# A two-hop graph layer with a routed feed-forward: edge comparison in PSUM, landings awaited by SyncE, other order of late columns, gate weights in token rows

**Trace summary.** One profiled execution on the slowest core, in us unless ns is written; L12 is line 12 of the kernel. 1 busy time (PEld: TensorE's weight loads), 2 busy tenths in 40 slices (PEclk: granted clock), 3 DMA queues, 4 the chain that ended last, 5 costly groups with the idle time before them and its releaser, 6 DMA issues.

```text
span 3374.0 us, 35934 instructions
## 1 busy us (share of the span) xinstructions
PE 2775.6 (82%) x11030; PEld 1934.5 (57%) x11030; DVE 1287.1 (38%) x3274; ACT 322.2 (10%) x933; POOL 1910.7 (57%) x1835
## 2 busy tenths in 40 slices
PE   3886677557789888999999999999888876999950
PEld 1474555344556555565555555444777765999950
DVE  7665333234253433444443333300232242222148
ACT  2500000000000000000000000000111122333321
POOL 4777777676777766777777777771012122232210
PEclk9998888778899899999999999999999986999985
DMA  9494555766888888865555552223444428888864
GB/s 299 101 330 149 168 171 166 291 242 241 299 314 301 303 306 305 286 196 181 168 172 181 174 153 82 89 87 107 112 124 118 131 77 255 248 248 248 247 193 139
DMA packets 487402, 675.07 MB, mean 200 GB/s; under 512 B 87501, under 2 KB 393403, under 8 KB 483980
## 3 DMA queue, kind: packets, MB, share of 16 engines
q1 hardware_dynamic: 226738, 367.66, 34.3%
q10 hardware_dynamic: 198378, 276.49, 24.1%
q0 software_dynamic: 62096, 28.61, 3.4%
HBM read 476.24 MB, written 303.66 MB: 231 GB/s over the span
## 4 chain that ended last, share of the span: by engine, by line
PE 71%; DMA 10%; issue 8%; DVE 6%; DVEq 2%; ACT 1%; POOL 0%; SPq 0%; ACTq 0%; POOLq 0%
PE row L1215 29%; PE row L1218 12%; DMA room<-adj 9%; PE col L1228 7%; PE col L1243 6%; PE row L1327 6%; PE col L1336 6%; PE row L1178 2%; ACT room L723 1%; PE turn L1318 1%; PE turn L1263 1%; DMA slot_in<-room,pos_t 1%; PE row L1272 0%; DVE G L983 0%; DVE room L1156 0%
## 5 line engine op out<-in xcount | busy, mean ns | idle before, releaser
L609 POOL DMA_INDIRECT adj<-tot_all,idx_all x1612 | 1693.8, 1051 | 599.5 <-issue 486.0
L1215 PE MATMUL row<-room 128*128 128x512 f32 x2352 | 1058.7, 611 | 251.6 <-issue 244.7
L1215 PEld LDWEIGHTS row<-room 128*128 128x128 f32 x2352 | 458.1, 196 | 828.4 <-issue 819.6
L1218 PE MATMUL row<-room 128*128 128x256 f32 x2450 | 541.2, 381 | 5.0 <-DMA room<-adj 5.0
L1218 PEld LDWEIGHTS row<-room 128*128 128x128 f32 x2450 | 468.5, 191 | 91.9 <-issue 29.2
L972 DVE TENSOR_TENSOR room<-row,room 128x256 f32<-128x256 f32 x49 | 20.8, 424 | 1050.7 <-PE row L1218 1034.3
L1228 PE MATMUL col<-room 128*128 128x256 f32 x1294 | 309.8, 398 | 53.4 <-DMA room<-adj 44.7
L624 POOL DMA_INDIRECT slot_in<-room,pos_t x98 | 95.1, 970 | 421.4 <-DVE pos_t L1065 398.8
L1228 PEld LDWEIGHTS col<-room 128*128 128x128 f32 x1294 | 255.1, 199 | 104.0 <-DMA room<-adj 53.8
L983 DVE TENSOR_TENSOR G<-col,G 128x512 f32<-128x512 f32 x191 | 131.8, 690 | 477.8 <-PE col L1228 242.3
L630 POOL DMA_INDIRECT moe_out<-room x113 | 120.4, 1066 | 321.7 <-DVE room L1128 317.6
(11 more groups left out here) (156 smaller groups left out, 1532.7 us busy)
## 6 DMA issues: line engine op xcount, KB each, us to landing
room<-adj SPq DMA_DIRECT2D x396, 448.0 KB, 6.5
adj<-zeros ACTq DMA_DIRECT2D x45, 3136.0 KB, 20.3
slot_in<-blank ACTq DMA_DIRECT2D x16, 6425.0 KB
room<-in_L_ffn_w SPq DMA_DIRECT2D x113, 512.0 KB, 4.4
room<-adj SPq DMA_DIRECT2D x168, 256.0 KB, 8.7
adj<-tot_all,idx_all POOLq DMA_INDIRECT x1612
room<-slot_in SPq DMA_DIRECT2D x113, 128.5 KB, 2.7
room<-in_L_ffn_b SPq DMA_DIRECT2D x113, 128.0 KB, 4.0
```

The costliest lines, as they stand in the source:

```text
L609: pool.indirect_dma_start(adj[:, :], bass.IndirectOffsetOnAxis(ap=idx_all[:, col:col + 1], axis=0), tot_all[:, col:col + 1], None).then_in ...
L1215: last = pe.matmul(row_bank[w % 2][:, :].rearrange("p (h d) -> p h d", h=2), block_, YZ[:, :, s, :], start=(s == 0), stop=(s == W - 1))
L1218: last = pe.matmul(row_bank[w % 2][:, D:2 * D], block_, YZ[:, 1, s, :], start=(s == 0), stop=(s == W - 1))
```

**Starting point.**

| what | before |
|---|---|
| median of 3 executions | 3368.83 us (3367.0 to 3379.01) |
| profiled execution's own time, span | 3375.97 us, 3374.0 us |
| TensorE busy (matmul) | 2775.6 us, 82% |
| GpSimd busy | 1910.7 us, 57% |
| VectorE busy | 1287.1 us, 38% |
| share of the chain that ended last: PE, DMA, issue, VectorE | 71%, 10%, 8%, 6% |

**Computes.**

```python
def spmm(edge_src, edge_dst, edge_val, h):
    return jax.ops.segment_sum(edge_val[:, None] * h[edge_src], edge_dst, num_segments=6250)

def _L0_gnn_ref(x, edge_src, edge_dst, edge_val, W, bias):
    h = x
    output = jnp.zeros((6250, 256), dtype=x.dtype)
    for k in range(2):
        h = spmm(edge_src, edge_dst, edge_val, h)
        output = output + h @ W[k]
    return output + bias

def _L0_ffn_ref(x, gate_w, gate_b, w1, b1, w2, b2, gamma, beta):
    topk_vals, topk_idx = jax.lax.top_k(x @ gate_w + gate_b, 2)
    topk_w = jax.nn.softmax(topk_vals, axis=-1)
    h = jax.nn.relu(jnp.einsum('bsh,ehf->bsef', x, w1) + b1)
    expert_out = jnp.einsum('bsef,efh->bseh', h, w2) + b2
    sel = jnp.take_along_axis(expert_out, topk_idx[:, :, :, None], axis=2)
    y = x + jnp.sum(topk_w[..., None] * sel, axis=2)
    mu, var = jnp.mean(y, axis=-1, keepdims=True), jnp.var(y, axis=-1, keepdims=True)
    return (y - mu) / jnp.sqrt(var + 1e-05) * gamma + beta
x = x + _L0_gnn_ref(_layernorm(x, axis=-1), src, dst, edge_weight, L0_gnn_W, L0_gnn_bias)
x = x + _L0_ffn_ref(_layernorm(x, axis=-1)[None], ...)[0]
```

**Modification.** VectorE's comparison of edges writes to PSUM and reads one operand there, in sub-chunks of 17 edge columns where there were 11, with 60 neighbours where there were 62 on either side. GpSimd no longer waits for the previous window's scatters to land inside each window; SyncE waits on their semaphores, and GpSimd only on those of two windows earlier. The plan of columns has other constants. The late pairs are taken from both ends in turn, and the token work between them is placed otherwise. The second expert matrix is loaded during the late columns. Each token row carries its gate weight as one more element; the expert steps multiply by it, and the last stage adds the two rows with identity matmuls on TensorE, in other group sizes.

```diff
-TWIN = 62
-SUB = 11
+TWIN = 60
+SUB = 17
+FIRST_SUB = 6
+CB = 3
...
-POOL_US = 1.36
+POOL_US = 1.265
+POOL_T0 = 28.0
+LANDING = 12.0
+LATE = 24.0
...
-    free = 130.0
+    free = 178.0
...
-        ready = 30.0 + POOL_US * chunk_at(w + 1) + 10.0
+        ready = POOL_T0 + POOL_US * chunk_at(w + 1) + LANDING
...
-        until = 30.0 + POOL_US * (chunk_at(w + 2) if w + 2 < W else COLS) + 10.0
+        until = POOL_T0 + POOL_US * (chunk_at(w + 2) if w + 2 < W else COLS) + LANDING + LATE
...
+ORDER = [a for k in range(PAIRS // 2) for a in (PAIRS - 1 - k, k)] + [PAIRS // 2]
...
-ROW = D + 1
+ROW = D + 2
...
-FG = 4
-FGS = [(i, min(FG, W - 1 - i)) for i in range(0, W - 1, FG)] + [(W - 1, 1)]
+FG = 6
+SIZES = [2, 4, 6, 6, 6, 6, 6, 6, 4, 2]
+FGS = [(sum(SIZES[:k]), n) for k, n in enumerate(SIZES)]
+FGS.insert(2, (W - 1, 1))
...
+        mine_bank = bank("mine")
+        eq = ctx.enter_context(nc.psum_tensor("eq", [P, 1024], F32))
+        turn, small = eq[:, 0:512], eq[:, 512:1024]
+        mix_bank = [[row_bank[0], row_bank[1], col_bank[0]], [col_bank[1], col_bank[2], mine_bank]]
+        def mix_at(g, m, r):
+            return mix_bank[g % 2][m // 2][0:r, (m % 2) * D:(m % 2 + 1) * D]
...
-                sp.wait_ge(built, w + 1)
+                sp.wait_ge(put[w % 4], 16 * puts_through(w, 4))
...
+            for i, a in enumerate(ORDER):
                 for v, s0, s1 in last_pieces(a):
                     slot, arrived = next_slot()
                     sp.dma_start(slot[:, 0:(s1 - s0) * P], piece_of(v, s0, s1)).then_inc(arrived, 16)
+                if i == 0:
+                    sp.wait_ge(a_used, W * (W // PIECE) + sum(len(jobs) for jobs in COLUMNS))
+                if i < X // 2:
+                    sp.dma_start(w2_sb[:, 2 * i * FH:2 * (i + 1) * FH, :], w2[2 * i:2 * i + 2].rearrange("e (k p) d -> p (e k) d", p=P)).then_inc(w2_in, 16)
...
+                    if c >= 2:
+                        pool.wait_ge(put[(c - 2) % 4], 16 * puts_through(c - 2, 4))
+                    sub_at = {j: n for n, (j, m) in enumerate(subs_of(c))}
                     for j in range(chunk_cols(c)):
                         col = chunk_at(c) + j
-                        if j % SUB == 0:
-                            pool.wait_ge(deduped, subs_before(c) + j // SUB + 1)
+                        if j in sub_at:
+                            pool.wait_ge(deduped, subs_before(c) + sub_at[j] + 1)
                         pool.indirect_dma_start(adj[:, :], bass.IndirectOffsetOnAxis(ap=idx_all[:, col:col + 1], axis=0),
                                                 tot_all[:, col:col + 1], None).then_inc(put[c % 4], 16)
-                        if j == 3 and c > 0:
-                            pool.wait_ge(put[(c - 1) % 4], 16 * puts_through(c - 1, 4))
-                            pool.engine_nop().then_inc(built, 1)
...
+                for k, signal in enumerate((tok_t, tok_copied)):
+                    for m in range(n):
+                        last = act.activation(tt[i % 3][0:r, m, k, 0:D], G[0:r, 2 * ORDER[i] + m, :], ACT.Identity,
                                               scale=tok_small[i % 2][0:r, 4, m:m + 1], bias=tok_small[i % 2][0:r, 5, m:m + 1])
-                last.then_inc(tok_t, 1)
+                    last.then_inc(signal, 1)
...
+            def tok_raise(i):
+                r, n = tok_shape(i)
+                act.wait_ge(tok_chosen, i + 1)
+                act.activation(gaps[0:r, 2 * i:2 * i + n], gaps[0:r, 2 * i:2 * i + n], ACT.Exp).then_inc(tok_raised, 1)
...
-            def final_weigh(g):
-                i, n = FGS[g]
-                r = LASTR if i == W - 1 else P
-                act.wait_ge(m_in[g % FR], 32 * (g // FR + 1))
-                for m in range(n):
-                    last = act.activation(y_a[g % FR][0:r, m, :], y_a[g % FR][0:r, m, :], ACT.Identity, scale=weights_1[0:r, i + m:i + m + 1])
-                last.then_inc(weighed, 1)
...
+                dve.tensor_copy(mine_bank[:, 0:n], key[:, own])
...
-                    mine = over(key[:, :], TWIN + j, [[1, m], [0, TWIN]])
+                    mine = over(mine_bank[:, :], j, [[1, m], [0, TWIN]])
                     same = eq[:, 0:m * TWIN].rearrange("p (j k) -> p j k", k=TWIN)
                     dve.drain()
                     dve.tensor_tensor(same, mine, over(key[:, :], TWIN + j + 1, [[1, m], [1, TWIN]]), ALU.is_equal)
...
+                dve.wait_ge(tok_raised, i + 1)
+                dve.tensor_scalar(den[0:r, 0:n], gaps[0:r, 2 * i:2 * i + n], 1.0, None, ALU.add)
...
+                dve.reciprocal(rows[:, :, 0, D + 1], den[0:r, 0:n])
...
             for i in range(PAIRS + 2):
                 if i < PAIRS:
                     tok_measure(i, q + i)
-                    tok_scale(i)
+                if i >= 2:
+                    tok_place(i - 2)
                 if 1 <= i <= PAIRS:
                     tok_choose(i - 1)
                 if i == PAIRS:
                     dve.drain()
                     dve.memset(done[:], 0.0).then_inc(counted, 1)
-                if i >= 2:
-                    tok_place(i - 2)
...
+                dve.tensor_scalar(xb[s % 2], xb[s % 2], x8[:, D + 1:D + 2], None, ALU.mult)
...
-                dve.tensor_tensor(ys[u], col_bank[s % 2][:, 0:D], xb[s % 2], ALU.add).then_inc(ys_kept, 1)
+                dve.scalar_tensor_tensor(out=ys[u], in0=col_bank[s % 2][:, 0:D], scalar=x8[:, D + 1:D + 2], in1=xb[s % 2],
+                                         op0=ALU.mult, op1=ALU.add).then_inc(ys_kept, 1)
...
+                dve.wait_ge(mixed, g + 1)
                 for m in range(n):
-                    dve.scalar_tensor_tensor(out=y_b[u][0:r, m, :], in0=y_b[u][0:r, m, :], scalar=weights_2[0:r, i + m:i + m + 1],
-                                             in1=y_a[u][0:r, m, :], op0=ALU.mult, op1=ALU.add)
+                    dve.bn_stats(stats[0:r, m, :], mix_at(g, m, r))
...
+                    last = dve.scalar_tensor_tensor(out=z_t[g % 2][0:r, m, :], in0=mix_at(g, m, r), scalar=mv[0:r, m, 0:1],
+                                                    in1=gamma_sb[0:r, :], op0=ALU.subtract, op1=ALU.mult)
+                    if m == n - 1:
+                        last.then_inc(mix_used, 1)
...
+            def sum_last(q, a, between):
+                wait(pe, col_kept, q - CB + 1)
                 pe.wait_ge(y_kept, W)
                 first = dict(last_blocks(a))
                 cuts = last_pieces(a)
                 for m, (v, s0, s1) in enumerate(cuts):
-                    if m > 0 and others:
-                        others.pop(0)()
                     slot = next_slot()
                     n = v - 2 * a
                     for s in range(s0, s1):
-                        last = pe.matmul(col_bank[q % 4][:, n * D:(n + 1) * D], slot[:, (s - s0) * P:(s - s0 + 1) * P], YZ[:, 0, s, :],
+                        last = pe.matmul(col_bank[q % CB][:, n * D:(n + 1) * D], slot[:, (s - s0) * P:(s - s0 + 1) * P], yz(s)[:, 0, :],
                                          start=(s == first[v]), stop=(s == W - 1))
                     last.then_inc(a_used, 1)
-                for other in others:
-                    other()
+                    if m == 0 and between >= 0:
+                        gate(between)
...
             pe.wait_ge(params_in, 96)
             for i in range(PAIRS + 2):
-                others = []
+                if i < PAIRS:
+                    sum_last(q + i, ORDER[i], i - 2)
+                else:
+                    gate(i - 2)
                 if 1 <= i <= PAIRS:
-                    others.append(lambda: turn_t(i - 1))
-                if 2 <= i:
-                    others.append(lambda: rank(i - 2))
-                if 1 <= i <= PAIRS:
-                    others.append(lambda: gate(i - 1))
-                if i < PAIRS:
-                    sum_last(q + i, i, others)
-                else:
-                    for other in others:
-                        other()
+                    turn_t(i - 1)
+                if i >= 2:
+                    rank(i - 2)
...
+            for g, (i, n) in enumerate(FGS):
+                u, r = g % FR, (LASTR if i == W - 1 else P)
+                pe.wait_ge(m_in[u], 32 * (g // FR + 1))
+                wait(pe, mix_used, g - 1)
+                for m in range(n):
+                    pe.matmul(mix_at(g, m, r), ident[0:r, 0:r], y_a[u][0:r, m, :], start=True, stop=False)
+                    last = pe.matmul(mix_at(g, m, r), ident[0:r, 0:r], y_b[u][0:r, m, :], start=False, stop=True)
+                last.then_inc(mixed, 1)
```

More of the change, by code:

```diff
@@ L34 @@
 ZS = 6
-assert COLS * P >= NE and FIRST % SUB == 0 and LC % SUB == 0
+assert COLS * P >= NE and SUB * TWIN <= 1024
 def chunk_at(c):
@@ L46, in subs_of @@
 def subs_of(c):
-    return [(j, min(SUB, chunk_cols(c) - j)) for j in range(0, chunk_cols(c), SUB)]
+    first = FIRST_SUB if c == 0 else 0
+    starts = ([0] if first else []) + list(range(first, chunk_cols(c), SUB)) + [chunk_cols(c)]
```

(105 more changed lines are left out.)

158 lines of the change are left out of this document (77 added, 81 removed).

**Estimate beforehand.** GpSimd's scatter pace was taken to bound the build until about 1,340 us, TensorE the rows after it and the expert steps. 3,369 - 130 (rows) - 30 (tail) - 20 (last stage) = 3,189 us; predicted 3,185, range 3,130 to 3,255.

**After the run.** The kernel now needs 6.6% less time.

The changed kernel takes 3153.64 us (median of 4 executions, 3152.31 to 3155.07) where the kernel before, run beside it, takes 3373.92 us: ratio 0.9344, 95% interval 0.9314 to 0.9374. The profiled execution took 3153.9 us with a span of 3152.0 us, 222.0 us less than before.

What follows compares the result with a forecast made beforehand.

Steps and rivals of the forecast that it cites:

- The rows: forecast 130 us earlier: Build of the matrix: of a GpSimd gain of 110 to 160 us, 130 reaches the rows' end, before at 2,370 us.
- The step from GpSimd's pace to its first 900 scatters: Build: at some 1.29 us a scatter, about the first 900 are through 110 to 160 us earlier.
- The next step: Rows after the first 900 scatters: TensorE is busy without pause on the same work, so 130 us reaches their end.
- a term that the sum put at nothing: Plan of columns: about 50 blocks more go from the rows to the late columns; no time counted for it.
- the 1,340 us of the forecast: Build: until about 1,340 us TensorE is fed by the build of the matrix, at the pace set by GpSimd.
- The forecast's guess that DMA, at 86% busy: Build: DMA engines already 86% busy at 303 GB/s, so part of the rows' gain may be lost there.
- only change place: Late columns: they take about 50 blocks more, which the rows get rid of; no gain counted but the tail.
- The case in which the forecast saw a slower kernel: DMA holds the build at its old pace, 25 late pairs each stall TensorE 5 us: about 3,430 us; slower: chance 0.02.
- The tail: forecast 30 us off: Last late column to first expert matmul, read as 69 us: alternating long and short pairs and early weights save 30 us.
- The expert steps: forecast unchanged: Expert steps: they stay bound by TensorE and take the same time.
- The last stage: forecast 20 us less: Last stage of 124 us: VectorE's weighted sum of 20.5 us leaves it, TensorE may partly replace it; 20 us less.
- Its first wait: Last stage: VectorE's first wait shrinks; no size given.

**Why the prediction was right in direction and size, and where steps failed.**

**The main cause.** The kernel became 222 us faster in the profiled executions, and 120.5 us of it lie in the build of the matrix, whose end TensorE's rows follow: they end at 2249.2 us where it was 2369.7 us. GpSimd issues a scatter each 1.26 us where it was up to 1.48 us. Two parts of the change make that, and both were shown apart. With the comparison put in PSUM alone, the kernel before went from 3364.7 to 3298.6 us and the rows ended 71 us earlier. With only the waits for landings given back to GpSimd, the changed kernel went from 3153.6 to 3199.1 us and the rows ended 51.5 us later.

**How VectorE slows GpSimd.** In the trace of before, scatters that start while VectorE runs an operation with two inputs in SBUF take 1.53 and 1.66 us and end 0.84 us after that operation; the others beside them take 0.95 to 0.96 us. Of the 281 scatters that start during such a comparing operation 258 are stretched, together by 145 us. After the change, with one input in PSUM, 278 of 279 keep their time under longer operations. The Trainium skill, "SBUF — State Buffer", section "Who interferes with whom", says that "A DVE instruction with two SBUF inputs contends with a GpSimd instruction that reads SBUF". The trace agrees with it, at some 0.6 to 0.7 us for each of the two scatters shown.

**The rows: forecast 130 us earlier, measured 120.5.** The step from GpSimd's pace to its first 900 scatters held: they were to be through 110 to 160 us earlier, and the 900th starts at 1180.5 us where it was 1330.2, 150 us earlier. The next step failed, that this reaches the end of the rows because TensorE's work there is the same. TensorE waits only 69 us less up to the end of the rows (303.9 us idle where it was 373.0); the other 51 us are work that it does not do there or does faster (1945.3 us busy where it was 1996.7). Of these, some 22 us are the 52 blocks that the new plan of columns moves behind the rows, a term that the sum put at nothing; the 512-column matmuls give some 20 more, at a mean of 602 ns where it was 611. So that 120.5 lies near 130 is in part luck. With the old constants of the plan put back alone the rows ended 30 us later and the late columns were 15.6 us shorter.

The rows were also not fed at GpSimd's pace all the way. In the kernel before, the chain of work that ended last has its last long wait for a read of the matrix, 23.9 us, up to 1391.8 us, later than the 1,340 us of the forecast, and between 590 and 1275 us the chain after still holds eight such waits of 30 to 32 us. The forecast's guess that DMA, at 86% busy, would swallow part of the gain pointed at the right place. These waits come from the 6.45 MB fills of the expert slots: with the fills 15 windows later the waits moved to 1183 to 1736 us, TensorE was busy for 62 us more before 1300 us and 40 us less in the 300 us after, and the total did not fall (3166.3 us). So GpSimd's pace was not the only limit of the build, and moving the fills gains nothing. The Trainium skill, "DMA: Bandwidth & Descriptors", section "Queues, rings and completion order", has each DMA engine take turns between the queues it has work for. That agrees with reads that wait some 30 us while fills from another queue run; no run here shows the turns themselves.

**The late columns: "only change place", measured 65 us shorter.** This step failed. With 52 blocks more to sum, 22 us of work, they took 344.5 us where it was 409.5. In the kernel before TensorE stood 68.4 us in 23 waits for ScalarE's normalized rows; the transposes of a pair came there after the first short piece of the next one. After the change that wait is 2.5 us, and the mean granted clock of the stretch is 0.97 where it was 0.92; TensorE is busy for 324 us of it where it was 340. With the transposes alone put back in their old place the wait is 21.5 us and the kernel takes 3178.0 us, 24 us more. That place is thus part of the cause. The rest of the 66 us of wait went with what else changed in this stage (a signal after the first copies of the normalized rows, the order of VectorE's token work, fewer rank matmuls); these were not run apart, and how they share it stays open. The case in which the forecast saw a slower kernel, three banks for columns that stall TensorE by 5 us in each of 25 late pairs, did not come: TensorE is idle for 20 us in all of the stretch. (Its 3,430 us does not add up either: 25 stalls of 5 us on 3,369 us are 3,494.)

**The tail: forecast 30 us off, measured 9.4.** This step failed too, first by a misreading: the piece of the chain at 2752 us was taken for the last late column, which started at 2779.2 us, so there were 45.5 us to the first expert matmul and not 69. The new order of pairs does shorten this tail, but for nothing: with the natural order it is 44.4 us where it is 36.1, the late columns are 9.2 us shorter, and the kernel takes 3159.1 us, within the error of the changed one.

**The expert steps: forecast unchanged, measured 427.1 to 425.0 us.** They held, though VectorE multiplies by the gate weights there now.

**The last stage: forecast 20 us less, measured 25.0.** VectorE's weighted sum of 20.5 us went to TensorE, whose 54.9 us there run mostly beside VectorE's 73 us; before VectorE was 97.5 us busy. Its first wait was to shrink and did not: it was 10.0 us for ScalarE's weighting and is 10.8 us for TensorE's first sums. The mean granted clock of the stretch is 0.81; what the lower clock takes back was not measured apart.

Together the forecast was 180 us and the trace shows 222. The missing 42 us are the late columns' 65 and 5 more in the last stage, less 21 in the tail and 10 in the rows, with 2 from the expert steps. Misses of both signs stand in it: without the late columns' gain, which the sum had put at nothing, the kernel would have taken some 3,219 us, still in the range but above the 3,185 us forecast and not below. That the total came as close as it did is in part luck.

**To carry to other kernels.**

Where GpSimd issues DMAs at its limit, see how long one takes beside an operation of VectorE and without it; an input of that operation in PSUM can take the stretch away at little cost in VectorE's own time. Then take the waits for landings off the issuing engine as well, since a faster issuer runs straight into them. In a pipelined tail, look at which engine the busiest one waits for after each short piece: moving the dependent work behind a longer one gained more than another order of the pieces.

**What was not expected of the hardware.**

- A scatter of GpSimd that starts while VectorE runs an operation with two inputs in SBUF takes 1.53 to 1.66 us for 0.95, in the rows shown, and one that started 0.15 us ahead of it keeps 0.96; averaged over all 1,612 it is 1051 ns before and 964 ns after.
- Comparing in PSUM costs VectorE little: 682 elements took 868 ns from SBUF and 874 ns with one operand and the result in PSUM, by the trace of the kernel with that part alone, and one copy of 0.2 us for each of the 49 windows comes on top.
- Faster scatters lengthened GpSimd's wait for landings from 81.1 to 131.5 us.
- Large fills from another queue made reads of the matrix wait 24 to 32 us in both places where they were put; in later windows they gave TensorE 62 us first and took 40 us in the next 300.
